# Four one-column instructions for each normalisation bias, in place of one over two tensors

## The diff under test

Each of the two places that make a bias now has a loop over the four rows of a partition. The mean is the one tensor operand, one column wide; the reciprocal is a per-partition scalar, and -1.0 the second scalar. The semaphore is raised by the last of the four.

```diff
@@ scales_of (update) @@
                     dve.wait_ge(u["rstd" + key], r + 1)
-                    dve.scalar_tensor_tensor(sh[q][:, :], bn[q][:, :, 1], -1.0, rs[q][:, :], ALU.mult, ALU.mult
-                                             ).then_inc(u["shift" + key], 1)
+                    for j in range(R):
+                        ins = dve.tensor_scalar(sh[q][:, j:j + 1], bn[q][:, j, 1:2], rs[q][:, j:j + 1], -1.0, ALU.mult,
+                                                ALU.mult)
+                    ins.then_inc(u["shift" + key], 1)
@@ scales (layers) @@
                     dve.wait_ge(f["rstd"], r + 1)
-                    dve.scalar_tensor_tensor(n_sh[q][:, :], n_mv[q][:, :, 0], -1.0, n_rs[q][:, :], ALU.mult,
-                                             ALU.mult).then_inc(f["shift"], 1)
+                    for j in range(R):
+                        ins = dve.tensor_scalar(n_sh[q][:, j:j + 1], n_mv[q][:, j, 0:1], n_rs[q][:, j:j + 1], -1.0,
+                                                ALU.mult, ALU.mult)
+                    ins.then_inc(f["shift"], 1)
```

## The program it belongs to

```python
def _layernorm(x, axis=-1, eps=1e-05):
    m = jnp.mean(x, axis=axis, keepdims=True)
    v = jnp.var(x, axis=axis, keepdims=True)
    return (x - m) / jnp.sqrt(v + eps)
...
    h = jnp.maximum(_layernorm(x, axis=-1), 0.0)
    x = x + _L0_gnn_ref(h, edge_index, edge_attr_128, ...)
    h = jnp.maximum(_layernorm(x, axis=-1), 0.0)
    x = x + _L1_gnn_ref(h, src, dst, ...)
    return x
...
    h = x @ Wemb
    for l in range(L):
        # Q, K, V; attention over the edges
        h = _layernorm(h + attn @ Wo[l] + bo[l], ln1_g[l], ln1_b[l])
        ffn = jax.nn.relu(h @ W1[l] + b1[l]) @ W2[l] + b2[l]
        h = _layernorm(h + ffn, ln2_g[l], ln2_b[l])
    return h
```

## The kernel as it stood

| | before |
|---|---|
| median of 3 runs | 3617.44 us (3616.12 to 3623.81) |
| the profiled execution | 3609.98 us, span 3608.2 us |
| PE (TensorE) busy | 3027.6 us, 84% |
| DVE (VectorE) busy | 2934.5 us, 81% |
| ACT (ScalarE) busy | 2530.6 us, 70% |
| POOL (GpSimd) busy | 2550.1 us, 71% |
| chain that ended last | PE 28%, DVE 27%, issue 17%, POOL 11% |

### Its profile

How to read it: one execution, slowest core, us unless ns; L and a number is a source line. 1 busy time by engine, 2 the same in 40 slices (tenths; PEclk the granted TensorE clock), 3 DMA queues, 4 the chain that set the end, 5 groups by cost and what they waited for, 6 DMA issues and landing times.

```text
span 3608.2 us, 63185 instructions
## 1 busy us (share of the span) xinstructions
PE 3027.6 (84%) x16511; PEld 2167.4 (60%) x16511; DVE 2934.5 (81%) x8172; ACT 2530.6 (70%) x5695; POOL 2550.1 (71%) x2282
## 2 busy tenths in 40 slices
PE   6653777877778799999999999999999999999930
PEld 1212555655556567777777777777776666676620
DVE  8975999999998668888887788888878899999930
ACT  1323777777777788888888888888887777787720
POOL 2654888888882167878885788788857777777566
PEclk9996999999999999999999999999999999999965
DMA  2005344443434333333333433333335455555432
GB/s 82 1 1 169 120 131 130 127 132 123 130 123 125 116 106 102 116 112 105 113 112 105 119 106 113 112 112 106 114 104 159 143 150 144 148 146 149 136 104 79
DMA packets 276778, 417.47 MB, mean 116 GB/s; under 512 B 93922, under 2 KB 99058, under 8 KB 276196
## 3 DMA queue, kind: packets, MB, share of 16 engines
q1 hardware_dynamic: 234852, 349.17, 31.1%
q0 software_dynamic: 41600, 64.54, 6.8%
HBM read 244.12 MB, written 170.76 MB: 115 GB/s over the span
## 4 chain that ended last, share of the span: by engine, by line
PE 28%; DVE 27%; issue 17%; POOL 11%; ACT 7%; DMA 6%; SPq 3%; DVEq 0%; POOLq 0%; ACTq 0%
PE ps L1011 9%; DVE x_bn L324 5%; POOL n_out L764 4%; PE ps L1026 3%; PE ps L1025 3%; POOL n_scaled L759 3%; DVE x_sum L1453 3%; DVE n_norm L1704 3%; PE ps L988 3%; DVE n_bn L324 2%; DMA dst_rows<-h_tab,dst_place 2%; DVE x_out L1469 2%; DVE x_sum L1463 2%; POOL src_rows L748 2%; ACT L1166 2%
## 5 line engine op out<-in xcount | busy, mean ns | idle before, releaser
L759 POOL TENSOR_TENSOR n_scaled<-n_norm,g_rows 128x512 f32<-128x512 f32 x369 | 481.0, 1303 | 342.3 <-DVE n_norm L1704 339.1
L1011 PE MATMUL ps<-n_T,w 128*128 128x512 f32 x1476 | 703.8, 599 | 10.9 <-ACT n_relu L1238 10.8
L764 POOL TENSOR_TENSOR n_out<-n_scaled,c_rows 128x512 f32<-128x512 f32 x369 | 532.5, 1443 | 102.3 <-POOL n_scaled L759 102.3
L1215 ACT ACTIVATE n_norm<-n_in,n_sh,n_rs 128x128 f32<-128x128 f32 x1476 | 603.9, 482 | 0.0
L1025 PE MATMUL ps<-w,n_relu 128*128 128x128 f32 x2952 | 570.9, 275 | 0.0
L1026 PE MATMUL ps<-w,n_relu 128*128 128x128 f32 x2952 | 570.7, 275 | 0.0
L1238 ACT ACTIVATE n_relu<-ps,folded 128x512 f32<-128x512 f32 x738 | 462.1, 678 | 96.5 <-PE ps L1011 95.5
L1704 DVE TENSOR_SCALAR n_norm<-ps,n_bn,n_rs 128x128 f32<-128x128 f32 x1476 | 504.4, 404 | 13.5
L1025 PEld LDWEIGHTS ps<-w,n_relu 128*128 128x128 f32 x2952 | 446.0, 191 | 106.5 <-issue 106.5
L1011 PEld LDWEIGHTS ps<-n_T,w 128*128 128x128 f32 x1476 | 270.8, 192 | 312.6 <-issue 311.9
L1026 PEld LDWEIGHTS ps<-w,n_relu 128*128 128x128 f32 x2952 | 448.2, 192 | 0.0
(11 more groups left out here) (188 smaller groups left out, 6934.4 us busy)
## 6 DMA issues: line engine op xcount, KB each, us to landing
n_in<-h_tab SPq DMA_DIRECT2D x294, 256.0 KB, 2.7
h_tab<-n_out SPq DMA_DIRECT2D x246, 256.0 KB, 3.2
x_tab<-x_out SPq DMA_DIRECT2D x123, 256.0 KB, 3.6
h_tab<-h_out SPq DMA_DIRECT2D x123, 256.0 KB, 3.1
n_add<-x_tab SPq DMA_DIRECT2D x123, 256.0 KB, 3.1
x_in<-in_x SPq DMA_DIRECT2D x97, 256.0 KB, 2.7
out<-n_out SPq DMA_DIRECT2D x97, 256.0 KB, 2.5
e_rinv<-inv_tab SPq DMA_DIRECT2D x600, 32.0 KB
```

The costliest lines, as they stand in the source:

```text
L759: pool.tensor_tensor(out=n_scaled[q][:, :, :], in0=n_norm2[q][:, :, :], in1=wide(g2_rows[:, l, :]), op=ALU.mult).then_inc(f["scaled"], 1)
L764: ins = pool.tensor_tensor(out=n_out[q][:, :, :], in0=n_scaled[q][:, :, :], in1=wide(c_rows[:, l, :]), op=ALU.add)
L1011: mm = pe.matmul(bank(1 + k), w1[:, l, k * P:(k + 1) * P], n_T[r % 4][:, :], start=True, stop=True)
L1215: ins = act.activation(n_norm[r % 4][:, j, :], n_in[r % 8][:, j, :], ACT.Identity, bias=n_sh[q][:, j:j + 1], scale=n_rs[q][:, j:j + 1])
```

## Forecast, written ahead of the run

VectorE was taken to bound the update, while in the layers, with TensorE nearly full, VectorE time was mostly slack. The update's 30 us and the layers' 1 gave 3617 + 31 = 3648 us, range 3595 to 3710.

## On the chip

New time over old: 1.0268, so slower.

The kernel takes 3718.13 us (median of 4 runs, 3708.21 to 3722.82) against 3619.34 us for the kernel before (4 runs): a ratio of 1.0268, with a 95% interval of 1.0243 to 1.0294. The profiled execution has a span of 3721.0 us. It is 99 us slower, and lies above the range that was forecast.

A forecast was written before the change was run, and what follows sets the result against it.

The forecast's parts named there:

- a price of four instructions: Each bias: four one-column instructions take 0.6 us, 0.44 more than the free one; 108 us added in update, 162 in layers.
- the waits for GpSimd that the old form had: Bias instruction's time beyond 161 ns: 58.6 us in the update and 133.7 in the layers, expected to go.
- the update bound by VectorE: In the update VectorE is the fullest engine, 406.92 of 450 us, so its time decides the stage.
- the layers full of slack: In the layers TensorE is busy 584.03 of 600 us, VectorE only 487.01, so VectorE time is mostly slack.
- 50 ns for the scalar: Guessed share of a per-partition scalar in the 343 ns of a 128-column instruction, used to price one column.
- the new form doesn't wait: Both stages: the one-tensor form of the bias was expected not to wait for GpSimd.
- so that these go: Both stages: the bias's waits, 58.6 us in the update and 133.7 in the layers, vanish with the one-tensor form.
- 20 of its 50 us: Update: about 50 us more on VectorE, some of it absorbed where VectorE waits anyway, so 30 us.
- 30 foretold: Update's loss: 108 us added, 59 removed, about 50 more, some absorbed, so 30 us.
- some 3720 us: Slower case: the new form waits for GpSimd as well, so the whole 0.44 us a bias is added without relief.
- The layers, put at 1 us: Layers: about 28 us more on VectorE, an engine with a fifth of its time idle, costs 1 us.
- 28 foretold: Layers' bias on VectorE: 162 us added, 134 removed, about 28 more.

## Looking back

### Why the prediction was wrong

The prediction was 3648 us, made of a price of four instructions, less the waits for GpSimd that the old form had, with the update bound by VectorE and the layers full of slack. Measured were 3718.13 us against 3619.34.

**The main cause.** Each bias costs 0.42 us more VectorE time (0.58 us for four instructions, 0.16 for the old one when it runs freely). That is 103 us in the update, where VectorE sets the pace, and the waits for GpSimd that were to make up for it went away only in part: 58.6 us of them left the bias, and 34.8 us came back at other instructions. Five kernels show that the update's length follows VectorE's work there (both counted from the first bias of the update to the first of the layers, in us):

| how a bias is made | VectorE busy in the update | length of the update | the kernel |
|---|---|---|---|
| one two-tensor instruction (before) | 839.2 | 980.1 | 3616.77 |
| one reciprocal that never waits | 837.0 | 978.6 | 3620.22 |
| the old instruction, three one-column ones behind it | 896.0 | 1032.1 | 3712.92 |
| four one-column ones, in the update alone | 917.7 | 1053.7 | 3694.13 |
| four one-column ones, in both stages (the change) | 917.9 | 1054.7 | 3718.13 |

With 79 us more work for VectorE the update takes 75 us longer, and with 57 more it takes 52. By the medians 77 of the 99 us are lost in the update (3694.13 us with the change there alone) and 24 in the layers (3641.20 us with it there alone).

TensorE's granted clock fell as well, from a mean of 0.92 of full speed to 0.89 in this stretch, and its 3974 matmuls were busy 778.7 us in place of 738.3. That isn't the cause of the update's loss: in the chain of work that ended last TensorE holds 41 us of this stretch before and 16 after, VectorE 648 and 770.

**Right: the price.** It was put at 0.44 us a bias, from a longer instruction with a per-partition scalar; it measured 0.42. One of its terms, 50 ns for the scalar, was a guess that came out well: a one-column instruction takes 204 ns, where the free two-tensor one takes 161.

**Right: the new form doesn't wait.** 2460 one-column instructions lasted 201 to 216 ns, with GpSimd busy 67% of the span.

**The step that failed: "so that these go"**, that is, that the waits would vanish with the form that had them. They were taken for a property of the bias instruction, and 58.6 us were subtracted in the update. They belong to the meeting of the two engines: taken from the bias, they turn up at a VectorE instruction near by that overlaps GpSimd's 1.27 us addition, mostly one that reads two tensors from SBUF. With a bias that never waits and lasts 178 ns, the bias lost 54.4 us in the update and the addition x_sum took up 54.9. In the full change waits came back at the product m_mean (17.9 to 43.4 us) and the scan m_den (32.5 to 41.8), 34.8 us against the 58.6. The update's account by VectorE's rows is then 103 added, 58.6 removed and 34.8 given back, 79 us, against 76 in the trace and 77 by the medians. The prediction also let 20 of its 50 us be absorbed where VectorE waits anyway; almost nothing was. Of the 47 us by which it missed the update (30 foretold, 77 measured), 35 are the waits that came back and some 18 the absorption, less 5 by which the price was put too high.

The prediction also named some 3720 us, for a new form that itself waits for GpSimd. That the measured time lies there is luck, as the mechanism is another: the new form never waits, others do.

**The layers, put at 1 us, cost 24.** The sum of the bias alone was about right (28 foretold, 19.7 measured, 193.1 to 212.8 us). What was missed are again the waits elsewhere: e_sum 97.3 to 129.9 us and den_small 12.7 to 44.6, 64.5 us. So VectorE got some 84 us more there, and a part of it showed, although VectorE was busy only 487 of 600 us before (503 after). GpSimd's wait for VectorE's normalised tiles grew from 339.1 to 430.3 us. An idle fifth is an average: at moments the tiles wait on VectorE. Which of those moments carry the 24 us was not isolated, nor how much of them is TensorE's, whose 12010 matmuls in the layers were busy 2121.2 us in place of 2103.7.

The Trainium skill ("SBUF — State Buffer", "Who interferes with whom") says that a VectorE instruction with two SBUF inputs contends with a GpSimd instruction that reads SBUF, and that "Issue order, not op shape, decides who blocks." The pair shown here agrees. In the kernel before, the scan e_sum came first and GpSimd's addition waited, 2.17 us in place of 1.27:

```profile
2211.36 1.28 DVE L1635 TENSOR_TENSOR_SCAN e_sum<-same,e_sum,e_val 128x512 f32<-128x512 bf16 x1
...
2211.54 2.17 POOL L764 TENSOR_TENSOR n_out<-n_scaled,c_rows 128x512 f32<-128x512 f32 x1 [0.27 <-POOL n_scaled L759]
```

In the kernel after, the four bias instructions in front of the scan delay it by about 0.4 us, and the order is the other way round:

```profile
2257.83 0.58 DVE L1684 TENSOR_SCALAR n_sh<-n_bn,n_rs 128x1 f32<-128x1 f32 x4
2258.33 2.15 DVE L1637 TENSOR_TENSOR_SCAN e_sum<-same,e_sum,e_val 128x512 f32<-128x512 bf16 x1
...
2258.12 1.27 POOL L764 TENSOR_TENSOR n_out<-n_scaled,c_rows 128x512 f32<-128x512 f32 x1 [0.27 <-POOL n_scaled L759]
```

Now the scan waits 0.87 us and the addition is quick. Over the run n_out's mean fell from 1443 to 1336 ns (39.4 us less for GpSimd) while e_sum's rose from 1351 to 1804 (32.6 us more for VectorE): nearly a swap. Other pairs don't follow the order of their recorded starts: in the kernel before, a bias that began at 538.75 us waited 1.67 us, until a GpSimd addition that began only at 539.27 was over, and so did 23 of the update's 246, this one among them. Why these wait is open. What GpSimd got back is no gain for the kernel that any run showed; VectorE, the fuller of the two in the layers, paid for it.

### What to carry to other kernels

A wait for a shared resource that the trace shows at one instruction may not be removed with that instruction: ask which instruction behind it uses the same resource, and count the wait as gone only if the two engines no longer meet. Splitting a small instruction has a fixed price (here 0.42 us for four in place of one, with one column each), and on the engine that fills the stage it shows: of 79 us more VectorE work in the update, 75 came out as time. To see what a change could win by taking waits from one instruction, take them away at next to no price: here one reciprocal in place of the bias gave a ratio of 1.0006 (0.9996 to 1.0016), so there was nothing to win at that place. What the waits would be worth if the two engines didn't meet at all, no run shows.

### What the runs showed of the hardware

- VectorE's one-column instruction with one per-partition scalar took 201 to 216 ns alone and 0.58 us for four, a spacing of 0.125 us. It never waited for GpSimd, which was busy 67% of the span. A one-tensor instruction of the same kind on 32 columns did: den_small, whose one form lasted 167 to 181 ns in the kernel before, lasted up to 1104 ns after. The Trainium skill ("VectorE: DVE Perf Modes", "What auto-detection actually checks") lets one-source instructions between SBUF tiles whose outermost sizes are even or equal take a mode that uses both ports; the 32 columns behave as by that rule, while the single columns show no such contention.
- An unchanged instruction can lose or gain its waits from a shift of 0.4 us: x_sh's mean fell from 399 to 167 ns when three instructions were put behind it.
